# Graph attention and a routed expert layer: the router's small products in f16, one wide value product, and its row work moved between queues

## The chip, the cores and the metric

One core of a Trainium2 chip runs the kernel, in one launch. The time is device microseconds (us) of one execution. The engines are TensorE (PE in the rows, its weight loads PEld), VectorE (DVE), ScalarE (ACT), GpSimd (POOL) and SyncE (SP), which here only issues transfers.

## The reference, cut to what matters

```python
# x [3327,128] f32, adj [3327,3327] int32, 16 experts of hidden size 256
f   = layernorm(x)
Qn, Kn = cos_normalize(f @ Wq.T), cos_normalize(f @ Wk.T)
att = softmax(where(adj > 0, Kn @ Qn.T, -9e15), axis=1)
mask = (sum(adj, axis=1) > 0)[:, None]
x2  = x + 0.5 * (mask * (att @ f) + (1 - mask) * f) + 0.5 * f
f2  = layernorm(x2)
logits = f2 @ gate_w + gate_b
top_probs, top_idx = top_k(softmax(logits), 2); top_probs /= sum(top_probs)
out = x2 + sum over the 2 experts of
      top_prob * (silu(f2 @ w1[e]) * (f2 @ w2[e])) @ w3[e]
```

## The kernel before

The 3327 rows are padded to 26 tiles of 128, taken in pairs, so there are G = 13 chunks of 256 rows. The work has four stages: layer norm and the projections Q and K (to about 50 us), attention (50 to 324 us), the experts (324 to 433 us), and a last sum with the stores of the output.

**Attention.** For chunk `c` (256 rows whose output is made) TensorE takes 13 steps `u`, one for each pair of key tiles. A step has `scores` of a later step (LEAD = 3 ahead: two times three products of 256 columns, from f16 high and low halves of Q and K, and two of 128 columns that add the mask) and `values(c, u)`: two halves `a` times two key tiles `j` times three products into `o_ps[:, a]`. These are `p_hi` times the high half of f with a column of ones (129 columns), `p_hi` times the low half of f (128), `p_lo` times the first again (129). Between `scores` and `values` ScalarE makes `p_hi = exp` in f16, then `exp` in f32 in place, and VectorE takes the difference as `p_lo`. VectorE also turns the adjacency numbers of the next chunk into the mask. So each step goes TensorE, ScalarE, VectorE, TensorE, with three steps of lead between.

**The rows of a finished chunk.** While chunk `c+1` is in its steps, the 256 rows of chunk `c` go through an epilogue, written out by hand as calls at fixed steps of each engine's own program:
- ScalarE `evacuate` copies both halves of `o_ps` to `o_sb` after its step 1 (one copy of 2 x 129 columns). TensorE's `values(c, 0)` waits for it.
- VectorE `weights_begin` and `weights_end` (step 2) make the mixing weights. GpSimd `mix_output` makes x2 from four operations of 256 columns.
- VectorE takes mean and variance (step 6), GpSimd raises to the power -0.5, VectorE writes `f2` (step 8).
- TensorE `transpose_f2` (after its step 7): two f32 transposes, then ScalarE `copy_f2t` (its step 11), TensorE `gate_logits` (after its step 9): f32 products of 16 columns. VectorE finds the two experts (step 12) and, at step 0 of the chunk after, `one_hot`; TensorE `ranks` (after its step 1) counts with five products of 16 columns where each row goes.
- ScalarE `rows_high` and GpSimd `low_rows` write f2 as two f16 halves, twice, into `rows`; GpSimd `scatter_rows` sends them with four indirect transfers to `routed` in memory.

GpSimd also makes the low halves of the expert weights, one twelfth in each chunk. SP loads the adjacency matrix in four segments of a chunk, each as soon as the segment before it in the buffer has been masked. In its last chunk VectorE has no mask to make and in `last_step` works out the table of which tile of routed rows belongs to which expert.

**Experts.** There are 67 tiles of 128 routed rows. SP loads a tile (`load_tiles`), TensorE transposes it, VectorE or ScalarE copies it, TensorE multiplies by w1 and w2 (three products of 512 columns), ScalarE and VectorE make the hidden values, they are transposed, multiplied by w3 (six of 128), scaled by ScalarE and scattered by GpSimd. The first 27 tiles (EARLY) hold only rows of chunks 0 to 10 and go beside the epilogues of chunks 11 and 12. `EARLY` tiles 17 to 24 share SP with the padding stores.

The names above are the ones in the listing; the profile of before names `transpose_f2` as L664, `gate_logits` L670, `ranks` L679 to L683, `values` L656 to L658, `evacuate` L875, `low_rows` L497.

Of the kernel before, what the change touches and what calls it, by code (L numbers as in the profile page):

```python
# [44 lines left out]
def graph_attention_moe(nc, x, adj, Wq, Wk, gate_w, gate_b, w1, w2, w3, out):  # L45
# [23 lines left out]
    LO = D + 2  # L69
# [7 lines left out]
    with ExitStack() as ctx:  # L77
# [55 lines left out]
        o_sb = sb("o_sb", [P, 2, D + 1], F32)  # L133
# [6 lines left out]
        f2_t = sb("f2_t", [P, CH], F32)  # L140
# [4 lines left out]
        one_hot_sum = sb("one_hot_sum", [P, 2, E], F16)  # L145
# [42 lines left out]
        f2t_bank = misc[1][:, 0:CH]  # L188
# [28 lines left out]
        weights_ready, x2_ready, var2_ready, rstd2_ready = sem("weights_ready"), sem("x2_ready"), sem("var2_ready"), sem("rstd2_ready")  # L217
        f2_ready, gap_ready, one_hot_ready = sem("f2_ready"), sem("gap_ready"), sem("one_hot_ready")
        tails_ready, places_ready, place_steps = sem("tails_ready"), sem("places_ready"), sem("place_steps")
        rows_free, rows_hi_ready, rows_lo_ready, dest_steps, tail_steps = sem("rows_free"), sem("rows_hi_ready"), sem("rows_lo_ready"), sem("dest_steps"), sem("tail_steps")  # L220
# [15 lines left out]
        POOL_EP = 3  # L236
        DVE_EP = 13
# [24 lines left out]

        block = ctx.enter_context(nc.Block())
# [3 lines left out]
        def _(sp):  # L267
# [34 lines left out]
            with sp.Fori(2, G - 1) as c:  # L302
# [58 lines left out]
        def mix_output(c, ns, ep):  # L361

            xc = x_sb[:, bass.ds(c * CH, CH)].rearrange("p (a d) -> p a d", a=2)
            fc = f_sb[:, bass.ds(c * CH, CH)].rearrange("p (a d) -> p a d", a=2)
            wide = [P, 2, D]
            ep(ns.tensor_tensor(mix[:, :, :], o_sb[:, :, 0:D], small[:, 3, :].unsqueeze(2).to_broadcast(wide), ALU.mult))
            ep(ns.tensor_tensor(keep[:, :, :], fc, small[:, 4, :].unsqueeze(2).to_broadcast(wide), ALU.mult))
            ep(ns.tensor_tensor(mix[:, :, :], mix[:, :, :], keep[:, :, :], ALU.add))
            ns.tensor_tensor(xc, xc, mix[:, :, :], ALU.add).then_inc(x2_ready, 1)
# [7 lines left out]
        rows_hi = rows[:, :, 0:D // 2].bitcast(F16).rearrange("p (a k) d -> p a k d", a=2)  # L377
        rows_lo = rows[:, :, D // 2:D].bitcast(F16).rearrange("p (a k) d -> p a k d", a=2)
        f2_twice = f2[:, :, :].unsqueeze(2).to_broadcast([P, 2, 2, D])
# [3 lines left out]
        def _(pool):  # L383
# [58 lines left out]

            step(nc.gpsimd.memset(pad_rows[:, :], 0.0))
            step(nc.gpsimd.memset(pad_rows[:, D + 1:D + 2].bitcast(I32), NO_ROW))
# [8 lines left out]
            def attention_output(c):  # L453


                k = [0]

                def ep(ins):
                    k[0] += 1
                    ins.then_inc(pool_ep, 1)  # L460
                    pool.wait_ge(pool_ep, c * POOL_EP + k[0])
# [32 lines left out]
            def low_rows(c):  # L494

                pool.wait_ge(rows_hi_ready, c + 1)
# [933 lines left out]
```

## Time and profile before

| | us |
|---|---|
| median of 3 runs (lowest, highest) | 453.27 (453.18, 453.30) |
| the profiled execution's own time | 452.97 |
| its span, first to last instruction | 451.3 |
| PE busy | 401.0 (89%) |
| DVE busy | 363.1 (80%) |
| ACT busy | 319.0 (71%) |
| POOL busy | 263.6 (58%) |

An engine's busy time is the sum over its instructions of the time in which at least one of them ran. TensorE's matmuls overlap in time: a row gives each about 0.22 us, while the next one starts some 0.06 us after it. What a matmul costs is therefore read from the distance of two starts, not from its own length. The same holds in a smaller measure for VectorE and ScalarE.

### The profile page before, as it was taken

To read this page: it belongs to the slowest core of one execution; us is meant where nothing else is said; L and a number is where in the kernel's file an instruction comes from. 1 tells how busy PE (TensorE), PEld (TensorE's weight loads), DVE (VectorE), ACT (ScalarE), POOL (GpSimd) and SP (SyncE) were. 2 spreads that over 40 slices of the span, in tenths; PEclk is the share of its full clock that TensorE was granted. 3 is DMA by queue.
4 is the path that set the end of the run, shared out by engine and by line. 5 is a ranking of instruction groups with operands and counts; after the bars stand their busy time and mean duration, and the time that the engine had idled before them with its cause. 6 is when DMAs were issued, how large, how long until landed. Compare 5 with 4: busy or idle time off the path is not lost.

```text
span 451.3 us, 15075 instructions
## 1 busy us (share of the span) xinstructions
PE 401.0 (89%) x4868; PEld 345.6 (77%) x4868; DVE 363.1 (80%) x1086; ACT 319.0 (71%) x809; POOL 263.6 (58%) x335
## 2 busy tenths in 40 slices
PE   0787899999999999999999999999789979999910
PEld 0464799999999999999999999999655646666600
DVE  4999987888879797979798888888888657777716
ACT  1776867686868677777777786868568858888810
POOL 4644812356657575747474747576557776666730
PEclk9999999999999999999999999999989999999975
DMA  8600478647474756556474756210133433233139
GB/s 223 244 0 3 162 273 320 207 151 213 166 251 143 249 166 207 186 186 205 167 237 153 239 189 187 111 54 31 28 99 103 134 105 111 82 81 89 38 127 327
DMA packets 40681, 70.48 MB, mean 156 GB/s; under 512 B 5274, under 2 KB 22815, under 8 KB 40644
## 3 DMA queue, kind: packets, MB, share of 16 engines
q1 hardware_dynamic: 34356, 55.07, 39.3%
q0 software_dynamic: 5568, 13.24, 8.1%
q10 hardware_dynamic: 720, 1.70, 1.0%
q8 instruction: 19, 0.31, 0.3%
q14 instruction: 18, 0.15, 0.1%
HBM read 60.29 MB, written 10.69 MB: 157 GB/s over the span
## 4 chain that ended last, share of the span: by engine, by line
PE 45%; DVE 22%; issue 14%; SPq 5%; ACT 4%; DMA 4%; POOL 3%; DVEq 1%; POOLq 0%; ACTq 0%
PE bank L627 5%; PE bank L622 5%; PE bank L623 5%; PE bank L624 5%; PE o_ps L657 5%; PE o_ps L656 5%; PE o_ps L658 5%; DVE p_lo L1042 4%; POOL expert_rows L548 3%; DVE mask L1035 2%; SPq L318 2%; DVE ss L1008 1%; PE bank L749 1%; ACT bank L871 1%; DVE row_pick L1161 1%
## 5 line engine op out<-in xcount | busy, mean ns | idle before, releaser
L1042 DVE TENSOR_TENSOR p_lo<-bank,p_hi 128x512 f16<-128x512 f32 x169 | 115.8, 686 | 31.5 <-ACT bank L871 30.4
L870 ACT ACTIVATE p_hi<-bank 128x512 f16<-128x512 f32 x169 | 101.1, 598 | 55.0 <-PE bank L627 53.8
L656 PE MATMUL o_ps<-f_aug,p_hi 128*128 128x129 f16 x676 | 123.6, 219 | 0.8 <-DVE p_lo L1042 0.8
L657 PE MATMUL o_ps<-f_aug,p_hi 128*128 128x128 f16 x676 | 123.6, 220 | 0.0
L658 PE MATMUL o_ps<-f_aug,p_lo 128*128 128x129 f16 x676 | 123.1, 218 | 0.0
L871 ACT ACTIVATE bank<-bank 128x512 f32<-128x512 f32 x169 | 100.8, 596 | 0.0
L622 PE MATMUL bank<-qk_hi 128*128 (+1 forms) x338 | 91.9, 272 | 2.7 <-DVE mask L1035 2.7
L627 PE MATMUL bank<-id,mask 128*128 128x128 f16 x676 | 92.9, 219 | 0.0
L624 PE MATMUL bank<-qk_hi,qk_lo 128*128 (+1 forms) x338 | 92.1, 272 | 0.0
L623 PE MATMUL bank<-qk_lo,qk_hi 128*128 (+1 forms) x338 | 92.0, 272 | 0.0
L548 POOL DMA_INDIRECT expert_rows<-adj_sb,y_idx x67 | 65.8, 983 | 25.6 <-issue 21.5
L1035 DVE TENSOR_SCALAR mask<-adj_sb 128x512 f16<-128x512 int32 x169 | 75.4, 450 | 1.3 <-DMA adj_sb<-in_adj_dram 1.3
L627 PEld LDWEIGHTS bank<-id,mask 128*128 128x128 f16 x676 | 66.1, 98 | 7.7
L519 POOL DMA_INDIRECT routed_rows<-rows,row_i x52 | 54.2, 1042 | 27.3 <-DVE row_i L1166 16.4
L658 PEld LDWEIGHTS o_ps<-f_aug,p_lo 128*128 128x128 f16 x676 | 66.4, 98 | 0.0
L656 PEld LDWEIGHTS o_ps<-f_aug,p_hi 128*128 128x128 f16 x676 | 65.2, 96 | 0.9 <-DVE p_lo L1042 0.9
L657 PEld LDWEIGHTS o_ps<-f_aug,p_hi 128*128 128x128 f16 x676 | 65.4, 97 | 0.0
L497 POOL TENSOR_TENSOR rows<-f,rows 128x512 f16<-128x512 f32 x12 | 13.8, 1152 | 54.5 <-ACT rows L888 54.5
L1341 DVE TENSOR_TENSOR adj_sb<-adj_sb,bank 128x256 f32<-128x256 f32 x67 | 28.1, 420 | 10.6 <-ACT adj_sb L950 10.0
L950 ACT ACTIVATE adj_sb<-bank 128x256 f32<-128x256 f32 x67 | 25.7, 383 | 15.3 <-PE bank L751 14.4
L622 PEld LDWEIGHTS bank<-qk_hi 128*128 128x128 f16 x338 | 33.7, 100 | 3.5 <-issue 2.5
L624 PEld LDWEIGHTS bank<-qk_hi,qk_lo 128*128 128x128 f16 x338 | 32.9, 97 | 3.9
(175 smaller groups left out, 874.0 us busy)
## 6 DMA issues: line engine op xcount, KB each, us to landing
adj_sb<-in_adj_dram SPq DMA_DIRECT2D x24, 768.0 KB, 4.8
adj_sb<-in_adj_dram SPq DMA_DIRECT2D x12, 1024.0 KB
adj_sb<-in_adj_dram SPq DMA_DIRECT2D x12, 767.0 KB, 5.4
w_raw<-in_L_ffn_w_dram POOLq DMA_DIRECT2D x12, 512.0 KB, 6.0
adj_sb<-routed_rows SPq DMA_DIRECT2D x67, 65.0 KB, 1.9
out_dram<-x_sb SPq DMA_DIRECT2D x5, 320.0 KB, 4.2
qk_hi<-expert_rows SPq DMA_DIRECT2D x4, 320.0 KB, 7.2
qk_lo<-expert_rows ACTq DMA_DIRECT2D x4, 320.0 KB, 7.7
```

The costliest lines, as they stand in the source:

```text
L548: pool.indirect_dma_start(out=expert_out[:, :], out_offset=bass.IndirectOffsetOnAxis(ap=y_idx[:, b:b + 1], axis=0), in_=y_sb[:, b, :], in_ ...
L622: nc.tensor.matmul(to, q_hi, k_hi, start=True, stop=False)
L623: nc.tensor.matmul(to, q_hi, k_lo, start=False, stop=False)
L624: nc.tensor.matmul(to, q_lo, k_hi, start=False, stop=False)
L627: last = nc.tensor.matmul(s[:, j * CH + a * P:j * CH + (a + 1) * P], mask[:, a, key:key + P], id16[:, :], start=False, stop=(a == 1))
L656: nc.tensor.matmul(o_ps[:, a, 0:D + 1], p_hi[:, b, at], f[:, 0:D + 1], start=first, stop=False)
L657: nc.tensor.matmul(o_ps[:, a, 0:D], p_hi[:, b, at], f[:, LO:LO + D], start=False, stop=False)
L658: last = nc.tensor.matmul(o_ps[:, a, 0:D + 1], p_lo[:, b, at], f[:, 0:D + 1], start=False, stop=final)
L870: nc.scalar.activation(p_hi[:, b, :], bank[b][:, :], ACT.Exp).then_inc(p_hi_done, 1)
L871: nc.scalar.activation(bank[b][:, :], bank[b][:, :], ACT.Exp).then_inc(p_done, 1)
L1035: nc.vector.tensor_scalar(mask[:, :, at], adj_sb[:, :, at], 0.0, MASKED, ALU.is_le, ALU.mult).then_inc(mask0_done if isinstance(c, int) an ...
L1042: nc.vector.tensor_tensor(p_lo[:, b, :], bank[b][:, :], p_hi[:, b, :], ALU.subtract).then_inc(p_lo_done, 1)
```

## The change

- `gate_logits` works with f16 halves: VectorE's new `split_norm` (step 8) writes `f2_half`, TensorE transposes four f16 tiles (now before `values` of step 9) and multiplies with six products of 16 columns (after step 10).
- In `values` the first two products become one of 257 columns; `o_ps` and `o_sb` then hold the low sum apart, and it is added later.
- `ranks` takes three products, of 48, 32 and 16 columns.
- GpSimd makes the mixing weights itself and adds the two sums; VectorE's four small operations go.
- `rows_high` and `low_rows` go. Instead two DMAs on SP (for the last chunk on ScalarE's queue) copy `f2_half` to `rows`; they stand ahead of the adjacency segment 3.
- `evacuate` is two copies, between the two exponentials of step 2. `exp_gate` moves to step 0, the places (`tails`, `places`) one step earlier, and `last_step` is laid out anew.

```diff
-    LO = D + 2
+    LO = D + 1
...
+            def copy_rows(c):
+                wait_alone(sp, f2_lo_done, c + 1)
+                if at_least(c, 1):
+                    wait_alone(sp, rows_stored, c * 64)
+                for k in range(2):
+                    sp.dma_start(row_data[:, :, k, :], f2_data).then_inc(rows_in, 16)
+
             def load_adj(c, last=False):
                 for s in range(len(SEGS) - 1):
+                    if s == 3 and at_least(c, 3):
+                        copy_rows(c - 3)
...
             load_adj(G - 1, last=True)
+            copy_rows(G - 3)
+            copy_rows(G - 2)
...
             def attention_output(c):
-                pool.wait_ge(weights_ready, c + 1)
-                mix_output(c, nc.gpsimd, ep)
+                wait_alone(pool, o_evac, c * 2 + 2)
+                ep(nc.gpsimd.tensor_scalar(small[:, 0, :], total, 2.0, 2e-30, ALU.mult, ALU.max))
+                ep(nc.gpsimd.tensor_scalar(small[:, 4, :], total, 0.0, 0.5, ALU.is_le, ALU.max))
+                steps(1)
+                ep(nc.gpsimd.tensor_tensor(small[:, 3, :], small[:, 0, :], neg_one[:, :], ALU.pow))
+                ep(nc.gpsimd.tensor_tensor(mix[:, :, :], o_sb[:, :, 0:D], o_sb[:, :, LO:LO + D], ALU.add))
+                steps(2)
+                ep(nc.gpsimd.tensor_tensor(keep[:, :, :], fc, own, ALU.mult))
+                steps(4)
+                ep(nc.gpsimd.tensor_tensor(mix[:, :, :], mix[:, :, :], share, ALU.mult))
+                steps(6)
+                ep(nc.gpsimd.tensor_tensor(mix[:, :, :], mix[:, :, :], keep[:, :, :], ALU.add))
+                steps(7)
+                nc.gpsimd.tensor_tensor(xc, xc, mix[:, :, :], ALU.add).then_inc(x2_ready, 1)
...
             def values(c, u):
-                if u == 0 and at_least(c, 1):
-                    pe.wait_ge(o_evac, c)
                 for a in range(2):
+                    if u == 0 and at_least(c, 1):
+                        pe.wait_ge(o_evac, c * 2 + a - 1)
                     for j in range(2):
-                        nc.tensor.matmul(o_ps[:, a, 0:D + 1], p_hi[:, b, at], f[:, 0:D + 1], start=first, stop=False)
-                        nc.tensor.matmul(o_ps[:, a, 0:D], p_hi[:, b, at], f[:, LO:LO + D], start=False, stop=False)
+                        nc.tensor.matmul(o_ps[:, a, 0:LO + D], p_hi[:, b, at], f[:, 0:LO + D], start=first, stop=False)
                         last = nc.tensor.matmul(o_ps[:, a, 0:D + 1], p_lo[:, b, at], f[:, 0:D + 1], start=False, stop=final)
...
             def transpose_f2(c):
-                pe.wait_ge(f2_ready, c + 1)
-                for a in range(2):
-                    last = nc.tensor.transpose(f2t_bank[:, a * P:(a + 1) * P], f2[:, a, :], id32[:, :])
+                pe.wait_ge(f2_lo_done, c + 1)
+                for h in range(2):
+                    for a in range(2):
+                        last = nc.tensor.transpose(f2t_bank[:, h, a, :], f2_half[:, a, h, :], id16[:, :])
             def gate_logits(c):
-                    last = nc.tensor.matmul(logits_bank[:, a * E:(a + 1) * E], f2_t[:, a * P:(a + 1) * P], gate_sb[:, :],
-                                            start=True, stop=True)
+                    nc.tensor.matmul(to, f2_t[:, 0, a, :], gate_hi[:, :], start=True, stop=False)
+                    nc.tensor.matmul(to, f2_t[:, 0, a, :], gate_lo[:, :], start=False, stop=False)
+                    last = nc.tensor.matmul(to, f2_t[:, 1, a, :], gate_hi[:, :], start=False, stop=True)
             def ranks(c):
-                nc.tensor.matmul(r[:, 0:E], before16[:, :], oh[0], start=True, stop=True)
...
+                nc.tensor.matmul(r[:, 0:3 * E], before16[:, :], one_hot_sum[:, :, :], start=True, stop=False)
+                nc.tensor.matmul(r[:, E:3 * E], ones16[:, :], first, start=False, stop=False)
+                nc.tensor.matmul(r[:, 2 * E:3 * E], ones16[:, :], one_hot_sum[:, 1, :], start=False, stop=True).then_inc(rank_ps, 1)
...
+                    if at_least(c, 1) and u == 9 and not last:
+                        transpose_f2(c - 1)
                     values(c, u)
-                        if u == 7:
-                            transpose_f2(c - 1)
+                        if last and u == 8:
+                            transpose_slots(1)
+                        if last and u == 9:
+                            pe.wait_ge(sched_done, 1)
+                            transpose_f2(c - 1)
-                        if u == 9:
+                        if u == 10:
                             gate_logits(c - 1)
...
                 nc.scalar.activation(p_hi[:, b, :], bank[b][:, :], ACT.Exp).then_inc(p_hi_done, 1)
+                if u == 2 and at_least(c, 1):
+                    evacuate(c - 1)
                 nc.scalar.activation(bank[b][:, :], bank[b][:, :], ACT.Exp).then_inc(p_done, 1)
             def evacuate(c):
-                nc.scalar.copy(o_sb[:, :, :], o_ps[:, :, 0:D + 1]).then_inc(o_evac, 1)
+                for a in range(2):
+                    nc.scalar.copy(o_sb[:, a, :], o_ps[:, a, 0:LO + D]).then_inc(o_evac, 1)
-            def last_rows_high(c):
+            def last_rows(c):
                 act.wait_ge(rows_stored, 64 * c)
-                nc.scalar.copy(rows_hi, f2_twice).then_inc(rows_hi_ready, 1)
+                act.wait_ge(f2_lo_done, c + 1)
+                for k in range(2):
+                    act.dma_start(row_data[:, :, k, :], f2_data).then_inc(rows_in, 16)
...
+            def split_norm(c):
+                wait_alone(dve, f2_ready, c + 1)
+                if at_least(c, 1):
+                    wait_alone(dve, rows_in, c * 32)
+                nc.vector.tensor_copy(f2_half[:, :, 0, :], f2[:, :, :]).then_inc(f2_hi_done, 1)
+                wait_alone(dve, f2_hi_done, c + 1)
+                nc.vector.tensor_tensor(f2_half[:, :, 1, :], f2[:, :, :], f2_half[:, :, 0, :], ALU.subtract).then_inc(f2_lo_done, 1)
```

In the last chunk the calls of `last_step` stand as follows. Before: steps 2 weights, 5 statistics, 6 counts and sums, 7 norm and experts, 8 bases and rows, 11 the table's copy, 12 routing. After: 4 counts, 5 sums and experts, 6 statistics and bases, 7 rows, 8 norm and split, 9 the table's copy, 12 routing. After it the weights and `mix_output` of chunk 12 become `last_mix` on VectorE with one addition more, and `split_norm` follows at tile 2.

## Rows read from the trace of the kernel before

**Rows 1.** The page's head: the span.
```profile
span 451.3 us, 15075 instructions
```

**Rows 2.** Busy time by stretches: us, each engine's busy time, granted clock, DMA share, GB/s.
```profile
176.60:198.00 21.40, 21.27 (x299) 20.20 (x298) 18.42 (x56) 15.97 (x31) 13.17 (x17) 1.00 0.61 193
305.00:324.30 19.30, 18.52 (x268) 17.50 (x265) 16.74 (x58) 14.16 (x28) 13.09 (x19) 1.00 0.06 18
326.20:335.00 8.80, 7.58 (x52) 4.44 (x51) 7.23 (x30) 5.60 (x26) 3.76 (x4) 0.81 0.37 95
```

**Rows 3.** Timeline of TensorE, one step: start us, duration us, engine, line, operation.
```profile
172.62 0.22 PE L656 MATMUL o_ps<-f_aug,p_hi 128*128 128x129 f16 x1
...
173.30 0.27 PE L622 MATMUL bank<-qk_hi 128*128 x1
```

**Rows 4.** The same timeline around the transposes of f2, three chunks.
```profile
82.38 0.39 PE L664 MATMUL misc<-id,f 128*128 128x128 f32 x2
...
82.61 0.27 PE L622 MATMUL bank<-qk_hi 128*128 128x256 f16 x1
...
167.57 0.22 PE L658 MATMUL o_ps<-f_aug,p_lo 128*128 128x129 f16 x1
...
168.20 0.27 PE L622 MATMUL bank<-qk_hi 128*128 x1
...
189.32 0.20 PEld L664 LDWEIGHTS misc<-id,f 128*128 128x128 f32 x2 [0.30 <-DVE f L1106]
```

**Rows 5.** The same timeline at the gate products.
```profile
171.32 0.57 PE L670 MATMUL misc<-gate_sb,f_t 128*128 128x16 f32 x4
171.74 0.27 PE L622 MATMUL bank<-qk_hi 128*128 x1
```

**Rows 6.** The same timeline at the five products of the ranks.
```profile
179.54 0.17 PE L679 MATMUL misc<-one_hot_sum,before 128*128 128x16 f16 x1
...
179.67 0.27 PE L622 MATMUL bank<-qk_hi 128*128 x1
```

**Rows 7.** The same timeline at two f16 transposes of an expert tile.
```profile
332.21 0.28 PE L697 MATMUL bank<-id,adj_sb 128*128 128x128 f16 x2
332.32 0.38 PE L749 MATMUL bank<-w_hi,mask 128*128 x1
```

**Rows 8.** Timeline of ScalarE and TensorE at the start of a chunk.
```profile
176.62 0.37 ACT L875 COPY o_sb<-o_ps 128x258 f32<-128x258 f32 x1 [1.08 <-PE o_ps L658]
176.90 0.60 ACT L870 ACTIVATE p_hi<-bank 128x512 f16<-128x512 f32 x1
...
177.30 0.22 PE L656 MATMUL o_ps<-f_aug,p_hi 128*128 128x129 f16 x1
```

**Rows 9.** Timeline of VectorE and GpSimd in the epilogue.
```profile
178.70 1.08 DVE L1079 TENSOR_SCALAR small<-o_sb 128x2 f32<-128x2 f32 x1
...
180.09 0.32 POOL L500 TENSOR_SCALAR dest_i<-dest_i 128x4 int32<-128x4 int32 x1 [0.20 <-POOL rows L498]
...
183.12 0.73 POOL L369 TENSOR_TENSOR x_sb<-x_sb,mix 128x256 f32 x1 [0.17 <-POOL mix L368]
...
187.67 0.74 POOL L469 TENSOR_TENSOR small<-small,neg_half 128x2 f32<-128x2 f32 x1
```

**Rows 10.** Timeline of VectorE around one subtraction of 256 columns.
```profile
185.93 0.48 DVE L1092 BATCH_NORM_STATS2 stats<-x_sb 128x6 f32 x2
...
330.36 0.41 DVE L1341 TENSOR_TENSOR adj_sb<-adj_sb,bank 128x256 f32<-128x256 f32 x1
```

**Rows 11.** Timelines of TensorE, VectorE and ScalarE's DMA queue after attention.
```profile
324.07 0.22 PE L658 MATMUL o_ps<-f_aug,p_lo 128*128 128x129 f16 x1
325.35 0.28 PE L697 MATMUL bank<-id,adj_sb 128*128 128x128 f16 x2 [1.06 <-DMA adj_sb<-routed_rows]
...
327.59 0.28 DVE L1335 COPY mask<-bank 128x256 f16<-128x256 f16 x1
...
434.73 2.98 ACTq L971 DMA_DIRECT2D qk_lo<-expert_rows  x5
```

More of the change, by code:

```diff
@@ L139, in graph_attention_moe @@
         f2 = sb("f2", [P, 2, D], F32)
-        f2_t = sb("f2_t", [P, CH], F32)
+        f2_half = sb("f2_half", [P, 2, 2, D], F16)
+        neg_one = sb("neg_one", [P, 2], F32)
+        f2_t = sb("f2_t", [P, 2, 2, P], F16)
+        gate_hi = sb("gate_hi", [P, E], F16)
+        gate_lo = sb("gate_lo", [P, E], F16)
         logits = sb("logits", [P, 2, E], F32)
@@ L261, in load_values @@
             return values
+        row_data = rows[:, :, 0:D].rearrange("p (a k) n -> p a k n", a=2)
+        f2_data = f2_half[:, :, :, :].rearrange("p a h n -> p a (h n)").bitcast(F32)
         block = ctx.enter_context(nc.Block())
@@ L301, in _ @@
             load_adj(1)
[L302 removed]
+            load_adj(2)
+            load_adj(3)
+            with sp.Fori(4, G - 1) as c:
                 load_adj(c)
             load_adj(G - 1, last=True)
+            copy_rows(G - 3)
+            copy_rows(G - 2)
             def load_rows(t, b, at):
@@ L359, in _, with rows_of @@
             sp.wait_ge(out_stored, 16 * 7)
[L361 to L369, printed above, removed]
+        def rows_of(c):
+            return [t[:, bass.ds(c * CH, CH)].rearrange("p (a d) -> p a d", a=2) for t in (x_sb, f_sb)]
+        wide = [P, 2, D]
+        total = o_sb[:, :, D]
+        share = small[:, 3, :].unsqueeze(2).to_broadcast(wide)
+        own = small[:, 4, :].unsqueeze(2).to_broadcast(wide)
         def weight_parts(kind, e):
@@ L677, in ranks @@
                 r = rank_bank
-                oh = [one_hot_sum[:, a, :] for a in range(2)]
-                nc.tensor.matmul(r[:, 0:E], before16[:, :], oh[0], start=True, stop=True)
-                nc.tensor.matmul(r[:, E:2 * E], before16[:, :], oh[1], start=True, stop=False)
-                nc.tensor.matmul(r[:, E:2 * E], ones16[:, :], oh[0], start=False, stop=True)
-                nc.tensor.matmul(r[:, 2 * E:3 * E], ones16[:, :], oh[0], start=True, stop=False)
-                nc.tensor.matmul(r[:, 2 * E:3 * E], ones16[:, :], oh[1], start=False, stop=True).then_inc(rank_ps, 1)
+                first = one_hot_sum[:, 0:1, :].to_broadcast([P, 2, E])
+                nc.tensor.matmul(r[:, 0:3 * E], before16[:, :], one_hot_sum[:, :, :], start=True, stop=False)
+                nc.tensor.matmul(r[:, E:3 * E], ones16[:, :], first, start=False, stop=False)
+                nc.tensor.matmul(r[:, 2 * E:3 * E], ones16[:, :], one_hot_sum[:, 1, :], start=False, stop=True).then_inc(rank_ps, 1)
             def transpose_slots(k):
@@ L904, in chunk @@
                         f_high(2)
-                    if at_least(c, 2) and u == 2:
-                        rows_high(c - 2)
+                    if at_least(c, 2) and u == 0:
                         exp_gate(c - 2)
                     if at_least(c, 1):
-                        if u == 1:
-                            evacuate(c - 1)
                         if u == 6:
@@ L921, in _ @@
                     chunk(lot * 3 + (kind + 1), kind, lot * 4)
-            rows_high(G - 2)
             evacuate(G - 1)
@@ L1248, in epilogue_step @@
                     epilogue_norm(c)
+                if at == (8, 1):
+                    split_norm(c)
                 if at == (12, 0):
@@ L1349, in expert, with last_mix @@
                 gate_and_split(i, k8)
-            weights_begin(G - 1)
-            weights_end(G - 1)
+            def last_mix():
+                xc, fc = rows_of(G - 1)
+                dve.wait_ge(o_evac, 2 * G)
+                step(nc.vector.tensor_scalar(small[:, 0, :], total, 2.0, 2e-30, ALU.mult, ALU.max))
+                nc.vector.tensor_scalar(small[:, 4, :], total, 0.0, 0.5, ALU.is_le, ALU.max)
+                step(nc.vector.reciprocal(small[:, 3, :], small[:, 0, :]))
+                step(nc.vector.tensor_tensor(mix[:, :, :], o_sb[:, :, 0:D], o_sb[:, :, LO:LO + D], ALU.add))
+                nc.vector.tensor_tensor(mix[:, :, :], mix[:, :, :], share, ALU.mult)
+                step(nc.vector.tensor_tensor(keep[:, :, :], fc, own, ALU.mult))
+                step(nc.vector.tensor_tensor(mix[:, :, :], mix[:, :, :], keep[:, :, :], ALU.add))
+                nc.vector.tensor_tensor(xc, xc, mix[:, :, :], ALU.add).then_inc(x2_ready, 1)
             for i in range(EARLY):
@@ L1356, in _ @@
                 if i == 0:
-                    dve.wait_ge(weights_ready, G)
-                    mix_output(G - 1, nc.vector, step)
+                    last_mix()
                 if i == 1:
@@ L1369, in _ @@
                     epilogue_norm(G - 1)
+                    split_norm(G - 1)
                 if i == 4:
```

117 lines of the change are left out of this document (47 added, 70 removed).

## The prediction, made blind

> **What bounds the kernel now.** I read first the busy time by stretches, then TensorE's timeline inside one chunk, then the other engines' timelines where its epilogue hands work on. In a chunk in the middle TensorE is busy for 21.27 of 21.40 us, VectorE for 18.42, ScalarE 15.97, GpSimd 13.17 [rows 2]. So attention, 274 us of a span of 451.3 [rows 1], runs at TensorE's pace, and what its program no longer issues there comes off the time, as long as nobody else takes over. A chunk is 13 steps and three inserts: the transposes of f2, the gate products, the ranks. Read as distances of starts:
> - The twelve `values` products take 173.30 - 172.62 = 0.68 us [rows 3], 0.0567 each.
> - From the last of step 7 to the next step's first it is 168.20 - 167.57 = 0.63 [rows 4]; one product of 0.06 taken off, the f32 transposes cost 0.57. In chunk 1 the same two take 82.61 - 82.38 = 0.23 [rows 4]. The difference, 0.34, is a wait: the weight load at 189.32 sat idle for 0.30 until VectorE had f2 [rows 4].
> - The gate products: 171.74 - 171.32 = 0.42 [rows 5]. The ranks: 179.67 - 179.54 = 0.13 for five, 0.026 each [rows 6].
>
> The inserts are 1.12 us, which leaves 20.28 for 13 steps, 1.560 each, of which 0.88 is `scores`: four products of 128 columns and six of 256. At 0.055 to 0.057 for the narrow ones (two f16 transposes take 0.11, [rows 7]) a wide one costs 0.109 to 0.110.
>
> **The change part by part.**
>
> *The wide product.* It takes away 4 x 13 x 13 = 676 pairs at 2 x 0.0567 = 0.1133 and puts in 676 products of 257 columns. By the 256-column product they are 0.109 to 0.110, so a pair saves 0.0033 to 0.0043. I take 0.004: 0.21 us a chunk, 2.7 in all. Bounds: 0 if 257 columns cost what 129 and 128 do, 2.9 at the upper end.
> The Trainium skill (TensorE: Matmul & The Clock Gate, "Wait — 56ns, not 53.3ns?") has a warm matmul cost its columns at 2.4 GHz plus about 2.5 ns; by that a pair saves 2.5 ns, and this term would be 1.7.
>
> *The transposes.* Four f16 ones cost two pairs of rows 7, 0.22. That is what the two f32 ones cost without their wait, so only the wait can go: 0.57 - 0.22 = 0.35 in each of chunks 2 to 12, 3.9 us; nothing in chunk 1. Does it go? TensorE now asks for f2 after the `scores` of step 9: one step (1.54) and 0.87 later than the end of step 7, 2.4 us. At present f2 comes some 0.3 after that end. Between it and the request VectorE has one mask and the two operations of `split_norm`. At the 0.41 of its 256-column subtraction [rows 10] and a hop between each, an estimate from that row is 1.6 us. It is ready 0.5 before it is wanted. Upper bound: an operation of VectorE held up as the one of 2 columns was, 1.08 us beside a GpSimd operation [rows 9]; three of them take 3.5 with hops, and then TensorE waits 1.4 a chunk. I take the nearer row, 0.41, and no wait.
> `copy_f2t` now lies between ScalarE's exponentials of steps 11 and 12 as before, and the gate products ask for it 0.66 us after the transposes plus one step: hidden.
>
> *The gate products.* Six of 16 columns at the rank products' 0.026: 0.16 for 0.42, so 0.26 in each of 12 chunks, 3.1 us. Bounds: 0.057 each (the rate of 128 columns) gives 0.34 and saves only 1.0.
>
> *The ranks.* Three for five, 0.05 in each of 11 chunks, 0.6 us; bounds 0 and 0.7.
>
> The logits come one step later, and VectorE wants them at step 12. They are ready 0.2 us after its `p_lo` of step 12; it waits that long, and behind it stand a mask, the routing and `p_lo` of step 0. TensorE wants that `p_lo` three steps on, about 2 us of cover.
>
> *Evacuation inside step 2.* The copy took 0.37 us and the next operation began 0.28 later; it ended at 176.99, and TensorE's first product into `o_ps` started at 177.30 [rows 8]. Two copies end at about 176.99 and 177.27; TensorE wants the first half at 177.30 and the second 0.33 later, at 177.63. What hides them is `scores` of step 3. ScalarE now puts `p_hi` of step 2 ahead of them: its input is ready before the last `values` (0.66 us) starts, and with 0.28 of reaction and about 0.5 to the next start it is through 0.1 before that step ends. Cost 0, bound 0.2 a chunk, 2.4 in all. The `exp` of step 2 stands behind the copies; ScalarE gains by the `rows_high` that went.
>
> *GpSimd's weights.* x2 is now two small operations (0.32), one power (0.74), five wide ones (0.73) and four hops of 0.17 to 0.2 [rows 9]: 5.8 us from the evacuation, 177.5 to 183.3. Before, it was ready at 183.12 + 0.73 = 183.85 [rows 9], and VectorE took it at 185.93 [rows 10]. So it is half a microsecond earlier, 2.2 us ahead of VectorE in a chunk shorter by 0.87. VectorE loses four operations, one of 1.08 [rows 9] and three small, 1.6 us, and gets `split_norm` at twice 0.41. 17.7 busy of 20.5 is the share it has now.
>
> *SP and the rows.* `copy_rows` waits for the split and for the scatters of the chunk before. It stands ahead of adjacency segment 3, which itself waits for VectorE's last mask of the chunk, later than both. It adds two issues to the queue; the segment is needed 10 steps (15 us) later. Nobody waits: 0.
>
> *The last chunk and the experts.* In 305.00 to 324.30 TensorE idles 19.30 - 18.52 = 0.78 [rows 2], since VectorE has the table beside `p_lo`. It gives off the weights (1.6) and gets the split (0.9), later in the chunk; I take 0, bounds -0.8 and +0.8. Then TensorE ends at 324.07 and gets its first expert tile at 325.35, 1.06 of it a wait for the DMA [rows 11]. The table is now copied two steps earlier, which takes up to 1.1 off. But tile 1 was let through by VectorE only at 327.59 [rows 11], behind the mix, which now has one addition of 0.41 more and four small operations as before; after it the split costs 0.9. ScalarE swaps a copy of 512 columns (0.60 by `p_hi`, [rows 8]) for two DMA issues, at 2.98 / 5 = 0.60 each [rows 11]. So between -1.1 and +1.5; I take 0. Whatever is left of the experts and the end keeps its length.
>
> *Sum*: 2.7 + 3.9 + 3.1 + 0.6 = 10.3 us, a chunk of 20.53. The profiled execution is 452.97 with a span of 451.3 [rows 1] and 1.7 around it; it becomes 442.7. The median of the runs is 0.3 above the profiled one: 443.0.
>
> **The rivals.**
>
> *The wait for f2 stays.* For it: VectorE's 2-column operation took 1.08 us while GpSimd worked [rows 9], and GpSimd gets more to do. Against: in steps 8 and 9 GpSimd is at its scatters. It would leave 0.35 a chunk: 443.0 + 3.9 = 446.9.
> The Trainium skill (SBUF — State Buffer, "Who interferes with whom") says that VectorE and GpSimd share one pair of ports as an exclusive lock, and that a VectorE operation with two inputs in SBUF is held by a GpSimd one that reads there. The subtraction of `split_norm` is such an operation.
>
> *The wide product saves nothing*: 443.0 + 2.7 = 445.7. Nothing in the rows speaks for it; 257 is one more than a width that they show at full rate.
>
> *The start of the experts gains too.* With 0.81 as the mean granted clock in 326.20 to 335.00 [rows 2], TensorE is at 1.2 GHz for about 38% of it, 3.3 us, after it had idled; a shorter idle time could save half of that, 1.7, and the tile up to 1.1. Against: VectorE stays the gate. About 2 us: 441.0.
>
> *Slower: GpSimd's chain becomes the pace.* VectorE's program stops in step 6 until x2 is there, and `p_lo` of steps 7 on stands behind it. The chain has 2.2 us to spare, and the lead of three steps some 2 more. Past 5.8 + 4.2 = 10.0 us TensorE waits, and past 10.9 the chunk's whole gain is gone; each 0.1 more costs 1.1 us over 11 chunks. At 11.1 us it is 453.3 + 2.2 = 455.5. That needs eight operations 1.9 times as long as the rows show. Against: none of rows 9 is near that; for: the power on 2 columns shows that length has little to do with size there.
>
> **How the numbers follow.** Forecast 443.0: 0.58, its own range 441.2 to 444.8 (the bounds of the last chunk, the experts, the evacuation). Wait for f2: 0.12. Wide product: 0.08. Start of the experts: 0.12. Slower: 0.05. The remaining 0.05 are losses in between, 447.5 to 453. The range from 440.5 to 447.5 leaves out the slower case and the last. This measurement can tell 0.2%, 0.9 us, from no change: faster 0.92, the same 0.02, slower 0.06.
>
> **What would show it.** In the changed trace a middle chunk lasts 20.5 us. The `values` of a step take 0.664. The four transposes and six gate products cost 0.22 and 0.16 from start to start, with no idle of PE or PEld for `f2_half`; the evacuations show no idle of TensorE at a chunk's start, and x2 is written before VectorE is at step 6. TensorE's waits for `p_lo` beyond the one of 0.8 in the last chunk, a chunk over 21 us, or a first expert tile later than 1.3 us behind the last `values` would prove steps of this wrong. A saving of under 6 or over 13 us would mean that a term is missing.

## The result, and the profile after

| | before | changed |
|---|---|---|
| median of the runs, us | 453.23 (4 runs, 452.16 to 453.30) | 446.75 (4 runs, 445.50 to 447.75) |
| profiled execution, us | 452.97 | 446.4 |
| its span, us | 451.3 | 444.4 |
| instructions | 15075 | 13873 |

The ratio is 0.985, 95% interval 0.982 to 0.989. In two later comparisons the changed kernel came to 0.986 (0.984 to 0.988) and 0.982 (0.981 to 0.984). It is faster by 6.5 us; 10.3 were forecast. 446.75 is 3.75 above the predicted 443.0: inside the whole range of 440.5 to 447.5, but outside the 441.2 to 444.8 that the forecast gave its own case.

Stretches of the changed kernel by busy time: a middle chunk, the last chunk, the first five expert tiles (us; then busy time and instructions of each engine; granted clock, DMA share, GB/s). They answer [rows 2].
```profile
span 444.4 us, 13873 instructions
...
176.60:197.14 20.54, 20.54 (x249) 18.93 (x248) 19.39 (x54) 16.17 (x31) 13.83 (x21) 1.00 0.69 217
296.08:316.65 20.57, 18.57 (x223) 16.57 (x221) 16.84 (x56) 13.45 (x26) 12.38 (x19) 1.00 0.12 34
317.76:326.60 8.84, 6.27 (x38) 3.70 (x37) 7.34 (x30) 5.42 (x21) 2.96 (x4) 0.81 0.33 76
```
A middle chunk is 20.54 us for the 21.40 of [rows 2], and TensorE idles in none of it. The last chunk should have become shorter too and has become longer: 20.57 us, from 19.49 by the same reading (304.64 to 324.13). TensorE idles 2.00 us of it; it had idled 0.78.

TensorE's timeline of the changed kernel: a step's `values`, then the ranks, the transposes, the gate products, each to the next start; then the last chunk's waits and the first expert tiles. It answers [rows 3 to 7] and [rows 11].
```profile
172.14 0.27 PE L685 MATMUL o_ps<-f_aug,p_hi 128*128 128x257 f16 x1
172.25 0.22 PE L686 MATMUL o_ps<-f_aug,p_lo 128*128 128x129 f16 x1
...
175.90 0.18 PE L710 MATMUL misc<-one_hot_sum,before 128*128 128x48 f16 x1
...
175.97 0.27 PE L652 MATMUL bank<-qk_hi 128*128 x1
...
187.67 0.39 PE L693 MATMUL misc<-id,f_half 128*128 128x128 f16 x4
187.89 0.27 PE L685 MATMUL o_ps<-f_aug,p_hi 128*128 128x257 f16 x1
...
292.84 0.17 PE L700 MATMUL misc<-gate_hi,f_t 128*128 128x16 f16 x1
...
293.00 0.27 PE L652 MATMUL bank<-qk_hi 128*128 x1
...
312.44 0.28 PE L685 MATMUL o_ps<-f_aug,p_hi 128*128 128x257 f16 x1 [1.20 <-DVE p_lo L1070]
...
315.97 0.28 PE L685 MATMUL o_ps<-f_aug,p_hi 128*128 128x257 f16 x1 [0.79 <-DVE p_lo L1070]
...
316.65 0.27 PE L726 MATMUL bank<-id,adj_sb 128*128 128x128 f16 x2
...
320.40 0.29 PE L726 MATMUL bank<-id,adj_sb 128*128 128x128 f16 x2 [1.82 <-DVE mask L1354]
```
The pair is 0.11 and 0.055 apart, the ranks take 0.07, the transposes 0.22 with no wait, the gate products 0.16. In steps 9 and 12 of the last chunk TensorE waits for `p_lo`, 1.20 and 0.79. The first expert tile comes at once behind the last `values` (316.65 behind 316.59; before it came 1.28 later), but the second is held for 1.82 by VectorE.

Why `p_lo` of step 9 is late stands in the timelines of VectorE and GpSimd. First a middle chunk, then the last one:
```profile
183.86 0.60 DVE L1121 TENSOR_SCALAR f<-x_sb,mean_var,small 128x128 f32 x2
...
184.81 0.29 DVE L1130 CAST f_half<-f 128x256 f16<-128x256 f32 x1
185.25 0.72 DVE L1132 TENSOR_TENSOR f_half<-f,f_half 128x256 f16<-128x256 f32 x1 [0.15 <-DVE f_half L1130]
...
308.85 1.44 DVE L1121 TENSOR_SCALAR f<-x_sb,mean_var,small 128x128 f32<-128x128 f32 x2
310.32 0.65 DVE L1130 CAST f_half<-f 128x256 f16<-128x256 f32 x1
311.01 0.77 DVE L1132 TENSOR_TENSOR f_half<-f,f_half 128x256 f16<-128x256 f32 x1
311.71 0.68 DVE L1070 TENSOR_TENSOR p_lo<-bank,p_hi 128x512 f16<-128x512 f32 x1
...
309.52 2.79 POOL L529 TENSOR_TENSOR w_lo<-w_raw,w_hi 128x256 f16<-128x256 f32 x4
```
The same three operations take 1.6 us in the middle chunk and 2.9 in the last one, where GpSimd is at its four subtractions of weights from 309.52 to 312.31. `p_lo` stands behind them.

And ScalarE, in step 12 and at the experts:
```profile
313.54 0.58 ACT L914 COPY f_t<-misc 128x512 f16<-128x512 f16 x1 [2.85 <-PE misc L693]
314.02 0.60 ACT L902 ACTIVATE p_hi<-bank 128x512 f16<-128x512 f32 x1
...
334.19 1.36 ACTq L964 DMA_DIRECT2D rows<-f_half  x2
335.59 0.19 ACT L973 COPY y_idx<-adj_sb 128x1 int32<-128x1 int32 x1 [1.09 <-issue]
```
The copy of the transposes waits 2.85 us for them and the exponential of step 12 stands behind it. Later two DMA issues hold ScalarE for 1.09 us between tiles 8 and 9.

**The ledger.** Forecast against the profiled executions, in us:

| stretch | forecast | measured | how it is read |
|---|---|---|---|
| before the first `values` | 0 | +0.35 | 50.49 to 50.84 |
| chunks 0 to 11 | -9.4 | -8.9 | start of the last chunk 304.64 to 296.08, less 0.35 |
| last chunk | -0.9 | +1.1 | 19.49 to 20.57 |
| experts and end | 0 | +0.6 | last `values` 7.48 earlier, the span 6.9 shorter |
| around the span | 0 | +0.3 | 452.97 - 451.3 and 446.4 - 444.4 |
| sum | -10.3 | -6.6 | |

Over half of the miss, 2.0 of 3.7, is in the last chunk.

One thing in the stretch of the experts differs between executions of one and the same kernel: TensorE's granted clock. The same 3.4 us in two profiles of the changed kernel, first the one above, then the one of `a0_again` further down (TensorE alone: busy time, granted clock, DMA share, GB/s):
```profile
322.00:325.40 3.40, 3.31 (x18) 0.54 0.23 58
322.00:325.40 3.40, 3.09 (x21) 1.00 0.29 61
```
In the first TensorE is at 1.2 GHz for most of it, in the second at 2.4 GHz throughout, though it had idled the same before: 1.82 and 0.75 us in the one, 1.79 and 0.75 in the other. Tile 9 then starts 19.73 and 18.78 us behind the last `values`. The two profiles of the table of stretches both have a mean of 0.81, so they compare fairly with each other; what makes the clock fall in one execution and not in the next isn't shown. About 1 us in the experts is therefore no sign of an edit.

### The profile page after: what moved, and what is told of

Read it like the earlier page. It is cut to its first block, busy times and chain, and to the rows that moved or that the text cites. A ratio compares the mean times of both kernels' runs of the same rounds, so it can differ in the third digit from the quotient of the medians.

```text
span 444.4 us, 13873 instructions
## 1 busy us (share of the span) xinstructions
PE 394.3 (89%) x4218; PEld 330.4 (74%) x4218; DVE 371.9 (84%) x1063; ACT 321.3 (72%) x809; POOL 272.1 (61%) x375
## 4 chain that ended last, share of the span: by engine, by line
PE 65%; DVE 13%; issue 8%; SPq 4%; DMA 3%; POOL 3%; ACT 2%; POOLq 0%; ACTq 0%; DVEq 0%
PE o_ps L685 16%; PE o_ps L686 8%; PE bank L657 8%; PE bank L652 8%; PE bank L653 8%; PE bank L654 8%; POOL expert_rows L578 3%; PE bank L781 2%; DVE ss L1036 2%; SPq L340 1%; PE bank L794 1%; PE bank L783 1%; PE bank L782 1%; DVE p_lo L1070 1%; DMA x_sb<-in_x_dram 1%
## 5 line engine op out<-in xcount | busy, mean ns | idle before, releaser
L685 PE MATMUL o_ps<-f_aug,p_hi 128*128 128x257 f16 x676 | 130.9, 273 | 2.0 <-DVE p_lo L1070 2.0
L686 PE MATMUL o_ps<-f_aug,p_lo 128*128 128x129 f16 x676 | 121.8, 219 | 0.0
L1063 DVE TENSOR_SCALAR mask<-adj_sb 128x512 f16<-128x512 int32 x169 | 87.8, 524 | 3.3 <-DMA adj_sb<-in_adj_dram 3.3
L685 PEld LDWEIGHTS o_ps<-f_aug,p_hi 128*128 128x128 f16 x676 | 65.6, 97 | 9.2 <-DVE p_lo L1070 2.4
L556 POOL DMA_INDIRECT routed_rows<-rows,row_i x52 | 53.4, 1028 | 20.5 <-DVE row_i L1192 10.5
L490 POOL TENSOR_SCALAR small<-o_sb 128x2 f32<-128x2 f32 x12 | 3.0, 246 | 56.1 <-ACT o_sb L910 56.1
L652 PEld LDWEIGHTS bank<-qk_hi 128*128 128x128 f16 x338 | 32.7, 97 | 5.6 <-DVE qk_lo L1026 2.2
L529 POOL TENSOR_TENSOR w_lo<-w_raw,w_hi 128x256 f16<-128x256 f32 (+1 forms) x48 | 34.7, 748 | 0.3
L653 PEld LDWEIGHTS bank<-qk_lo,qk_hi 128*128 128x128 f16 x338 | 32.8, 97 | 0.0
```

The source lines that it names most:

```text
L556: pool.indirect_dma_start(out=routed[:, :], out_offset=bass.IndirectOffsetOnAxis(ap=row_i[:, j:j + 1], axis=0), in_=rows[:, j, :], in_offs ...
L652: nc.tensor.matmul(to, q_hi, k_hi, start=True, stop=False)
L653: nc.tensor.matmul(to, q_hi, k_lo, start=False, stop=False)
L685: nc.tensor.matmul(o_ps[:, a, 0:LO + D], p_hi[:, b, at], f[:, 0:LO + D], start=first, stop=False)
L686: last = nc.tensor.matmul(o_ps[:, a, 0:D + 1], p_lo[:, b, at], f[:, 0:D + 1], start=False, stop=final)
L1063: nc.vector.tensor_scalar(mask[:, :, at], adj_sb[:, :, at], 0.0, MASKED, ALU.is_le, ALU.mult).then_inc(mask0_done if isinstance(c, int) an ...
```

## The experiments

Every kernel here is the changed one with the edit shown, timed in five rounds beside the kernel before.

### The last chunk: two causes, each taken away alone

The first run is the changed kernel itself, the base of the other three.

> The changed kernel again, as the reference of this set: 446.8 us, within 1 us. If the last chunk's two waits of TensorE (1.20 and 0.79 us in its trace) belong to the program and not to one execution, they are there again, at the same places.

Measured: 446.11 us (0.9859, 0.9839 to 0.9879).

**Low weights later.** In the last chunk GpSimd's subtractions wait for VectorE's split (`c` is there the chunk before, whose epilogue it is):
```diff
                 pool.wait_ge(w_hi_done, c + 1)
+                if isinstance(c, int) and c == G - 2:
+                    pool.wait_ge(f2_lo_done, c + 1)
                 hi, lo = weight_parts(kind, e)
```


> One wait added: in the last chunk GpSimd begins its low halves of the weights only when VectorE has split f2. Theory A, GpSimd's reads hold VectorE's norm, cast and subtraction (1.44, 0.65 and 0.77 us there, against 0.6, 0.29 and 0.72 in other chunks): these three fall to 0.6, 0.3 and 0.45, the wait for p_lo of step 9 from 1.20 to at most 0.2, and since all behind it moves, the time falls by 1.0 to 1.9 us. Theory B, the layout of the last chunk puts more on VectorE in steps 5 to 8 than TensorE's lead covers, whatever GpSimd does: the three operations may get shorter, but the wait stays over 0.8, and the time falls by less than 0.4.

**Copy of the transposes later.** ScalarE's copy moves behind the exponentials of step 12:
```diff
-                        if u == 11:
+                        if u == 12:
                             copy_f2t(c - 1)
```


> ScalarE copies the transposed f2 after the exponentials of step 12 and not before them, in each chunk. Theory A: the second wait (0.79 us for p_lo of step 12) comes from the order on ScalarE, where the late copy holds up the exponentials; it goes, the time falls by 0.5 to 0.8 us, and a middle chunk keeps its 20.54. Theory B: the gate products then come too late, in the last chunk or in all: no gain, or a loss of up to 12 x 0.3 us if TensorE waits for the copy in each chunk.

**Both edits.**

> Both edits. If the two waits are one chain (late split, late transposes, late copy, late exponential), the weights' edit alone takes most of both, and the two together fall by 1.2 to 2.0 us; if they are independent, by the sum of the two, 1.5 to 2.7. TensorE's waits for p_lo in the last chunk: under 0.3 in all.

Measured: 444.70 us (0.9824, 0.9808 to 0.9840) with the weights later, 1.4 less than the changed kernel; 446.41 (0.9872, 0.9847 to 0.9897) with the copy later and 446.06 (0.9863, 0.9845 to 0.9881) with both, no gain where 0.5 to 0.8 and at least 1.2 had been expected. VectorE's timeline with the weights later:
```profile
309.59 0.68 DVE L1123 TENSOR_SCALAR f<-x_sb,mean_var,small 128x128 f32<-128x128 f32 x2
310.30 0.29 DVE L1132 CAST f_half<-f 128x256 f16<-128x256 f32 x1
310.63 0.43 DVE L1134 TENSOR_TENSOR f_half<-f,f_half 128x256 f16<-128x256 f32 x1
```
Without GpSimd beside them the three take 1.4 us, not 2.9. TensorE's waits for `p_lo` in the last chunk then read so (us in total, times, longest), with the weights later, with the copy later, and for both edits only the wait that is then left, for the first expert rows:
```profile
PE o_ps L687 <- DVE p_lo L1072: 0.8, 1, 0.8
```
```profile
PE o_ps L685 <- DVE p_lo L1070: 1.2, 1, 1.2
```
```profile
PE bank L728 <- DMA adj_sb<-routed_rows: 1.6, 2, 1.1
```
Each edit removes one of the two waits and leaves the other. From the gate products of the chunk ahead (292.84 in the changed kernel) to the last `values` (316.59) the traces show 23.75 us for the changed kernel, 22.38, 22.77, and 21.53 with both; every further trace with neither edit gave 23.74 to 23.76 (23.83 where the wide product is two again), every one with both 21.53 or 21.54. So the last chunk's loss has these two causes, 1.4 and 1.0 alone and 2.2 together. From start to start each costs about 0.2 more than its idle time of 1.20 or 0.79, since idle time is counted only from the end of the last product.

The medians show only the first edit, and that gain isn't secure either: the changed kernel, run once more later, came to 445.19 (0.9824), where 446.1 to 446.8 was expected. With both edits the gather of the first expert rows is waited for, 1.14 us, which gives back half at once. And further on TensorE waits for row loads around tiles 20 to 27: from tile 20 to 27 twelve traces show between 11.7 and 14.4 us, with no order by edit, and two executions of one and the same kernel 2.4 apart. A median over five runs can't part 1 us from that, nor from the clock at the start of the experts: with the weights later TensorE is at 1.2 GHz from about 3.5 to 10 us behind the last `values`, in the changed kernel from about 5 to 9.

### Three edits of order together, with SP for the last copies

**SP issues the last rows.** The two row copies of the last chunk move from ScalarE to SP, between its loads of tiles 14 and 15:
```diff
-                if i == 7:
-                    last_rows(G - 1)
...
-            load_tiles(8, 0, PADS_AT - 8)
+            load_tiles(8, 0, 7)
+            copy_rows(G - 1)
+            load_tiles(15, 7, PADS_AT - 15)
```


> The last chunk's two row copies are issued by SP between the loads of expert tiles 14 and 15 instead of by ScalarE behind tile 7 of the experts. Theory: ScalarE's next operation stood idle 1.09 us behind those two issues at 334.19, and tile 9 started 0.66 us later against tile 8 than before; without them ScalarE is not held, tile 9 starts 2.2 - 0.6 us or less after tile 8, and all that follows is 0.5 to 0.9 us earlier: 445.2 to 445.6. Rival: the time is bound further on by tiles 20 to 24, which wait for loads, and nothing is gained: 446.1. Second rival: SP's loads of tiles 15 and 16 come late behind the copies' 1.3 us, and it is 0.5 or more slower.

Measured: 445.25 (0.9819, 0.9788 to 0.9849). TensorE's timeline, first product of tiles 7, 8 and 9:
```profile
332.92 0.39 PE L783 MATMUL bank<-w_hi,mask 128*128 x1
...
334.42 0.39 PE L783 MATMUL bank<-w_hi,mask 128*128 x1
...
336.00 0.39 PE L783 MATMUL bank<-w_hi,mask 128*128 x1
```
Tile 9 starts 1.58 us behind tile 8, where it was 2.27 in the changed kernel (334.05 to 336.32), 2.21 in its two other profiles, and 1.61 before. ScalarE's issues cost 0.6 to 0.7 us, as expected. SP spends 1.30 us on them, and from 336 to 352 TensorE waits for no row load. The median is 0.9 below 446.11, as expected too, but the changed kernel's own medians, 446.75, 446.11 and 445.19, differ by more than that.

**The three together**, run twice:

> Three edits of order together: GpSimd's low weights wait for the split in the last chunk but one, ScalarE's copy of f2 transposed stands behind the exponential of step 12, and SP issues the last row copies. With the first two the profiled last chunk had no wait for p_lo and attention ended 2.3 us earlier than in the changed kernel, of which 1.4 came through to the experts' tile 27 (365.85 to 363.92 is 1.9); with the third another 0.5 to 0.9. Theory: the gains add and the time is 443.2 to 444.2. Rival: the start of the experts is bound by the row gather and VectorE's mix, as the 1.14 us wait for the DMA in the first two alone indicates, and of all three only 1 us is left: 445.

> The three edits of order once more, to tell whether the 2.5 us between their time and the changed kernel's, measured in different calls, holds on one chip. Theory: the waits that the traces show gone (1.2 and 0.8 for p_lo, 1.1 of ScalarE) are the time, and it is 2.0 to 2.8 below the changed kernel's run beside it. Rival: the first two edits give nothing in the runs without a profile (their medians were 0.05 us apart from the changed kernel's), and it is only SP's 0.9.

> The changed kernel once more, as the base for the runs beside it. All theories: 446.1 to 446.8, attention's last values at 316.6 to 316.8, the experts' tile 27 at 365.9.

Measured: 443.60 (0.9799, 0.9770 to 0.9828) the first time, 443.51 (0.9773, 0.9750 to 0.9797) the second, beside the changed kernel's 445.19 (0.9824, 0.9806 to 0.9842) there. On one chip that is 1.7 us by the medians and 2.3 by the ratios (0.0051 of 453); 2.0 to 2.8 was expected. Against all three comparisons of the changed kernel (0.9854, 0.9859, 0.9824) both ratios of the three edits are lower; in the second set the intervals lie apart. This version beats both kernels.

### The product of 257 columns

```diff
-                        nc.tensor.matmul(o_ps[:, a, 0:LO + D], p_hi[:, b, at], f[:, 0:LO + D], start=first, stop=False)
+                        nc.tensor.matmul(o_ps[:, a, 0:LO], p_hi[:, b, at], f[:, 0:LO], start=first, stop=False)
+                        nc.tensor.matmul(o_ps[:, a, LO:LO + D], p_hi[:, b, at], f[:, LO:LO + D], start=False, stop=False)
```


> The 257-column product of p_hi is two again, of 129 and 128 columns, into the same place of o_ps; everything else is as in the changed kernel. The prediction's term: 676 pairs at 4 ns, 0.21 us a chunk, so 2.7 us slower than the changed kernel (446.1 to 448.8), a step's values back from 0.667 to 0.68 and a middle chunk from 20.54 to 20.75. Rival A, the pair costs 2.5 ns more: 1.7 us, chunk 20.67. Rival B, it saves nothing: same time, chunk 20.54. Rival C, the second weight load of p_hi is more than hidden and TensorE is held by it: over 3 us.

Measured: 449.34 (0.9910, 0.9885 to 0.9936), 3.2 us over the changed kernel's 446.11, or 2.3 by the ratios. A middle chunk of it, TensorE alone:
```profile
176.60:197.41 20.81, 20.81 (x302) 1.00 0.67 214
```
The chunk is 0.27 us longer, 52 pairs at 5.2 ns. Two rivals fall: 2.5 ns a pair would be 20.67, no saving 20.54. The third stays open: it had over 3 us, by a second weight load that holds TensorE, and 13 chunks at 0.27 are 3.5. No run parts what a further product costs from what its weight load costs. Against the kernel before it is a little less: its steps without an insert are 1.560 apart (181.24 to 187.48 in four), the changed kernel's 1.544 (179.07 to 186.79 in five), those of this run 1.567 (181.50 to 187.77 in four). 0.016 a step is 4.0 ns a pair, the forecast's figure. Why the two products in the new layout are slower by another 0.007 a step than the two of before isn't tried here.

### The transposes where they were

```diff
-                    if at_least(c, 1) and u == 9 and not last:
-                        transpose_f2(c - 1)
                     values(c, u)
+                    if at_least(c, 1) and u == 7 and not last:
+                        transpose_f2(c - 1)
```


> The four f16 transposes of f2 stand behind the values of step 7 again (in chunks 1 to 11), instead of ahead of those of step 9. In the changed kernel's trace f2_half of a middle chunk is ready at 185.97 and step 7's values end at about 185.25, so if TensorE took the transposes there it would wait about 0.7 us in each of 11 chunks: a middle chunk of 21.2 to 21.3 and 8 us more, 454, no faster than the kernel before. That is more than the 0.34 of before, since VectorE's split (0.29 + 0.72) is now in front. Rival: the split is done during TensorE's step as before, and 0.34 a chunk comes back, 3.8 us, 449.9. Third: f2 comes earlier when TensorE asks earlier, nothing is lost, 446.

Measured: 453.55 (1.0022, 0.9999 to 1.0046): no faster than the kernel before, 7.4 us over the changed kernel by the ratios. TensorE's timeline:
```profile
169.35 0.40 PE L693 MATMUL misc<-id,f_half 128*128 128x128 f16 x4 [0.62 <-DVE f_half L1132]
```
The wait is back, larger than before the change. From one such row to the next (190.70) a chunk is 21.35, 0.81 over 20.54; eleven of them are 8.9 us. The f16 transposes alone thus buy nothing: with the split in front of them f2 comes later, and at the old place that costs as much as the whole change gains.

### VectorE's order at the start of the experts

The prediction held that VectorE gates the experts' start. Here it copies tile 1's rows ahead of the mix, and gates tile 0's hidden rows ahead of the statistics and tails:
```diff
-                if i not in BY_ACT:
-                    copy_rows(i, i % 8)
                 if i == 0:
+                    copy_rows(0, 0)
+                    copy_rows(1, 1)
                     last_mix()
                 if i == 1:
+                    gate_and_split(1, 1)
                     stats_begin(G - 1)
...
-                gate_and_split(i, i % 8)
+                if i != 1:
+                    if i > 18:
+                        copy_rows(i, i % 8)
+                    gate_and_split(i, i % 8)
```


> VectorE's order at the start of the experts: it copies the transposed rows of tile 1 ahead of the last chunk's mix, and gates tile 0's hidden rows (L1360) ahead of the statistics and tails instead of behind them. Theory of the prediction (VectorE is the gate of the experts' start, whatever comes before): tile 1 starts 1.8 us earlier, at 318.4 for 320.5; the transposes of tile 0's hidden rows, which waited for VectorE until 322.08, start at 321.2, since the gating comes after the mix's 2.4 us and no longer after 1.3 us more; from tile 2 on 0.9 us is gained and most of it stays: 445.2 to 445.6. Rival: what is won there is only waited away by ScalarE or by tiles 8 to 24, and the time is the same, 446.1. Second rival: the statistics now come 0.4 later, f2 is late for the transposes of tile 4, and it is slower.

Measured: 446.50 (0.9838, 0.9814 to 0.9862). The changed kernel beside it had 445.19 (0.9824, 0.9806 to 0.9842): no gain, where 0.5 to 0.9 was expected, and no loss clear of the spread. TensorE's timeline:
```profile
319.67 0.27 PE L726 MATMUL bank<-id,adj_sb 128*128 128x128 f16 x2 [0.44 <-DMA adj_sb<-routed_rows]
...
321.71 0.44 PE L794 MATMUL bank<-id,adj_sb 128*128 128x128 f32 x2 [1.09 <-DVE adj_sb L1360]
...
324.29 0.55 PE L794 MATMUL bank<-id,adj_sb 128*128 128x128 f32 x2 [1.39 <-DVE adj_sb L1360]
```
Counted from the last `values`, tile 1 starts 1.4 us earlier than in the changed kernel (2.55 for 3.93) and tile 2 1.2 to 1.3 (4.85 for 6.04 and 6.14), as expected; but tile 3 only 0.3, and tile 4 0.6 later (10.98 for 10.40; 9.84 in the profile of the changed kernel that kept its full clock). The wait has moved to the second gating (324.29). VectorE's timeline has no idle time from its mix at 318.72 to 326.54, when it ends its third split of hidden rows: 9.29 us behind the last `values`, against 8.96 in two profiles of the changed kernel, where it doesn't idle before that point either. It gates the start by its sum, so an exchange of its operations moves the wait and not the end. How much of tile 4's delay is the order isn't parted from the clock, which is at 1.2 GHz here from about 7.5 to 10.5 us behind the last `values`. The second rival's reason is not it: the transposes of f2 show no wait in that trace (327.88).

With all four edits:

> The three edits of order of the run before (low weights later, copy of f2 transposed later, SP issues the last row copies) and VectorE's order at the start of the experts. Theory: the edits act at four different waits (p_lo in step 9, p_lo in step 12, ScalarE before tile 9, VectorE before tile 2) and add: 443.6 - 0.7 = 442.7 to 443.1. Rival: the first tiles are then bound by the row gather, whose wait was 0.87 us in the three, and nothing is added: 443.6.

Measured: 443.73 (0.9781, 0.9761 to 0.9801), against 443.51 for three beside it: the fourth adds nothing, as the rival had it. The rival's reason was the gather; VectorE's sum, as above, explains it as well. In its trace tile 4 starts 12.07 us behind the last `values`, 10.60 and 10.54 in the two with three edits.

## Why the prediction was right, and where not

- *The number*: it lies in the range partly by luck. The forecast's own case ended at 444.8; 446.75 falls in the part kept for rivals, beside the 446.9 of the rival in which the wait for f2 stays, and that wait went. A saving of under 6 us was to be the sign of a missing term, and 6.5 is close to it.
- *What bounds*: right. TensorE is busy for all of a middle chunk, 20.54 of 20.54, forecast 20.53. The gain is what its program no longer issues and waits for.
- *The wide product*: right, 4.0 ns a pair between the two kernels; undone alone it cost 5.2. Whether it is the product or its weight load that is saved isn't shown. The Trainium skill (TensorE: Matmul & The Clock Gate, "Wait — 56ns, not 53.3ns?") has a warm matmul cost about 2.5 ns beyond its columns; an estimate from that is a chunk of 20.67 with the product split again, and the measured 20.81 decides against it here.
- *The transposes' wait*: right in its size (0.22 with no wait) and its cause, and the largest risk to it, the later f2, is 1.7 us away: its halves are ready at 185.97 and asked for at 187.67, where 0.5 was reckoned. VectorE has the norm itself done at 184.46, 0.8 ahead of the end of step 7's `values`, where 0.3 behind it was reckoned; the split behind it takes 1.5 us, reckoned 1.6. The count of eleven chunks was wrong: in the last chunk the transposes of before had no wait (they stand at 317.25, and from 312 to 320 the trace shows no wait of TensorE), so 0.35 was never there, and in the chunk ahead of it (296.14) the wait was 0.18, not 0.34.
- *Gate and ranks*: right, 0.16 and 0.07 (0.08 reckoned).
- *Evacuation, GpSimd's weights, SP's rows in the loop*: cost 0, right. GpSimd's weights take 4.9 us (173.84 to 178.75) where 5.8 were reckoned, and VectorE's statistics start at 181.16. The slower rival didn't come about. But VectorE's load was misjudged: 19.39 us in a middle chunk for the 17.7 forecast, more than the 18.42 of before. TensorE still doesn't wait for it there.
- *The last chunk*: the step that failed. The waits were taken at 0, with bounds -0.8 and +0.8; they grew by 1.2, outside the bound, and the row that could have told it was in hand: [rows 9] show a VectorE operation held to 1.08 beside GpSimd. It was used as an upper bound for the middle chunks, where GpSimd issues scatters during most of the norm and the split, and not for the last one, where its weights' subtractions fall on the norm and the split. The second wait comes from ScalarE's order: the copy was judged "hidden" by the middle chunks, where the exponential behind it has a lead; in the last chunk TensorE has no `scores` of a next chunk in its last three steps, so it comes to the `values` of step 12 sooner. The prediction named this sign (waits for `p_lo` beyond 0.8) as the one that would prove it wrong.
- The Trainium skill (SBUF — State Buffer, "Who interferes with whom") was cited for the subtraction of two inputs. The trace agrees that it is held, 0.77 for 0.43. The same section has a cast and a `tensor_scalar`, of one tensor each, contend too when they run in a mode that uses both port pairs. No trace shows the mode, but both are held here, even more: the norm 1.44 for 0.68 and the cast 0.65 for 0.29.
- *The experts*: 0 was taken in -1.1 to +1.5. The 1.0 for the first tile came as figured, and was spent by VectorE at tile 1 (1.82 for 0.89) and by ScalarE's DMA issues, 0.7. The rival in which the shorter idle time keeps TensorE's clock up didn't show between these two profiles: the mean granted clock is 0.81 in both stretches, though another execution of the changed kernel keeps 1.00 there. The issues were reckoned as an exchange for a copy; they stand 1.36 us in one piece where ScalarE is needed.
- Not reckoned: 0.35 at the start, 0.3 around the span, 0.5 in the first twelve chunks. Of that 0.17 is the shorter wait of chunk 11, told above; nine middle chunks fell from 21.38 to 20.55 on the mean, by 0.83 and not 0.87. The other parts have no cause shown: the first `values` start anywhere from 50.72 to 51.68 in the traces of the changed kernel and its variants, and at 50.49 in the one of before.

## What to carry to other kernels

A sum made from a steady stage's rows holds for the steady stage: the last turn of the loop, and what lies behind it, has another set of engines beside it and shorter leads, so every "hidden" is to be judged there again with that turn's own rows. When an operation is put on VectorE, look for what GpSimd does in the same microseconds, in each stage by itself. Where an engine is busy without a gap through a stretch, an exchange of its operations moves the wait, and only work taken off it moves the end.

## What the runs showed of the hardware

- Three operations of VectorE on SBUF took up to twice as long while GpSimd was at tensor arithmetic there, also those with one input tensor: a 128 x 256 cast 0.65 us for 0.29, a pair of 128 x 128 norms 1.44 for 0.68, a 128 x 256 subtraction 0.77 for 0.43. `p_lo`, with one of its two inputs in PSUM, took no longer beside GpSimd: 0.68 us at 187.34 in the midst of four GpSimd subtractions, with a mean of 0.683 over the kernel. The masks of 128 x 512 have a mean of 0.524 us in the changed kernel and had 0.450; no run shows why.
- A row copy of 128 KB costs its issuing queue 0.6 to 0.7 us (1.26 to 1.30 for two on SP, 1.36 for two on ScalarE), and on ScalarE 1.09 us of idle time stand before the next operation.
- GpSimd's power on 2 columns takes 0.72 us (0.97 at another place of the same chunk), as long as its addition of 256 (0.72 and 0.79).
- TensorE's granted clock after the same idle times was 0.54 on the mean in one execution of the changed kernel and 1.00 in another (322.00 to 325.40).
